# Graph kernel with five layers on one Trainium2 core: the self-loop of layer 3 is added to the adjacency itself by GpSimd, layer 0's weight product drops its fourth part, and the last two units share less

## The diff under test

- Before layer 3, GpSimd adds the identity to the diagonal 128x128 blocks of the adjacency in SBUF (`own_node`, four blocks at a time), and takes it off again before layer 4. These are sixteen operations, eight for each layer. Each waits until the previous layer's product of that column group is done; units 0 to 3 are handled after GpSimd's work for units 2 to 5, the other four together at the layer's end. The 32 products with the identity are gone. TensorE waits for `own_nodes` before the diagonal tiles.
- Layer 0's combine uses three products for a block where it used four (the low half of y times the low half of the weights is left out).
- Three small transfers of layer 1 (`x_high`) are issued ahead of the transposes of groups 4 to 7, where they came after them.
- In units 7 and 8 of layer 4, two VectorE steps are one. Unit 7's last multiplication moves to GpSimd, and unit 8 uses other parts of the buffers.
- The order of the products between the combines is shifted in layers 0, 3 and 4. The set of products stays the same.

```diff
@@ -209,6 +209,7 @@
         hi_ready = sem("hi_ready")
         t_ready = sem("t_ready")
         s_ready = sem("s_ready")
+        own_nodes = sem("own_nodes")
         stored = sem("stored")
 
 
@@ -275,6 +276,9 @@
                 for g in range(G):
                     sp.wait_ge(s_ready, layer * G + g + 1)
                     if layer == 1 and g == G // 2:
+                        sp.wait_ge(masked_ready, Q * NM * B)
+                        for first in range(3):
+                            x_high(1, first)
                         sp.wait_ge(gate_const, 4)
                     if layer > 1:
                         sp.wait_ge(combined, min(layer, 3) * G - G + g + 1)
@@ -283,11 +287,6 @@
                         .then_inc(xT_in[g], 16)
                     if layer == 2:
                         x_high(1 + (g + 3) // G, (g + 3) % G)
-                if layer == 1:
-                    sp.wait_ge(masked_ready, Q * NM * B)
-                    x_high(1, 0)
-                    x_high(1, 1)
-                    x_high(1, 2)
                 if layer == 2:
                     for g in range(3, G):
                         x_high(2, g)
@@ -299,11 +298,22 @@
 
         @block.gpsimd
         def _(pool):
-            def root(n, blocks):
+            def root(n, blocks, at=0):
 
                 pool.wait_ge(var_ready, n + 1)
-                nc.gpsimd.tensor_tensor(rstd[:, 0:blocks], stat[:, 2, 0:blocks], mhalf[:, 0:blocks], ALU.pow)\
+                nc.gpsimd.tensor_tensor(rstd[:, at:at + blocks], stat[:, 2, 0:blocks], mhalf[:, 0:blocks], ALU.pow)\
                     .then_inc(rstd_ready, 1)
+
+            def own_node(layer, g):
+
+                pool.wait_ge(y_done, (layer - 1) * G + g + 1)
+                flat = adjT[:, :, :, :].rearrange("p q j c -> p (q j c)")
+                first = (g // 2 * JB + g * B) * 2 * GC + g % 2 * GC
+                skip = 2 * GC if g else 0
+                turn = flat[:, first - skip:first - skip + B * (2 * GC + P)].rearrange("p (b c) -> p b c", b=B)[:, :, skip:skip + P]
+                nc.gpsimd.tensor_tensor(turn, turn, eye8[:, None, :].to_broadcast([P, B, P]), ALU.add if layer == 3 else ALU.subtract,
+                                        saturate=False)\
+                    .then_inc(own_nodes, 1)
 
             def split_rows(layer, g):
 
@@ -341,17 +351,25 @@
             for g in range(G):
                 split_rows(1, g)
             pool.wait_ge(dinv_ready, 2)
+            pool.wait_ge(const_ready, CONSTS)
             for layer in (2, 3, 4):
                 for g, (_, nb) in enumerate(UNITS[layer]):
                     n = Q + (layer - 2) * G + g
-                    root(n, nb)
+                    root(n, nb, nb if layer == 4 and g == len(UNITS[-1]) - 1 else 0)
                     if layer == 2 and g < G - 1:
 
                         pool.wait_ge(rstd_ready, n + 1)
                         nc.gpsimd.tensor_tensor(xrow[:, g * B:(g + 1) * B, :], zc[:, :, :],
                                                 rstd[:, 0:B, None].to_broadcast([P, B, D]), ALU.mult).then_inc(rows_ready, 1)
+                    if layer == 4 and g == len(UNITS[-1]) - 2:
+                        b0 = UNITS[-1][g][0]
+                        pool.wait_ge(rstd_ready, n + 1)
+                        nc.gpsimd.tensor_tensor(xrow[:, b0:b0 + nb, :], zc[:, 0:nb, :],
+                                                rstd[:, 0:nb, None].to_broadcast([P, nb, D]), ALU.mult).then_inc(rows_ready, 1)
                     if layer < 4:
                         split_rows(layer, g)
+                        for own in {2: [0], 3: [1], 4: [2], 5: [3], 7: [4, 5, 6, 7]}.get(g, []):
+                            own_node(layer + 1, own)
 
 
         @block.scalar
@@ -513,7 +531,7 @@
 
                 return [slice(h * blocks // 2, (h + 1) * blocks // 2) for h in range(2)]
 
-            def norm(n, z, zc, sq, dst, ready, meanwhile=None):
+            def norm(n, z, zc, sq, dst, ready, meanwhile=None, at=0):
 
 
                 H = halves(z.shape[1])
@@ -532,7 +550,7 @@
                     meanwhile()
                 dve.wait_ge(rstd_ready, n + 1)
                 blocks = z.shape[1]
-                nc.vector.tensor_tensor(dst, zc, rstd[:, 0:blocks, None].to_broadcast([P, blocks, D]), ALU.mult)\
+                nc.vector.tensor_tensor(dst, zc, rstd[:, at:at + blocks, None].to_broadcast([P, blocks, D]), ALU.mult)\
                     .then_inc(ready, 1)
 
             def take_y(layer, g):
@@ -888,20 +906,32 @@
                                                                       ALU.add))
                     if layer == 4:
                         dve.wait_ge(own_done, g + 1)
+                        at = nb if g == len(UNITS[-1]) - 1 else 0
+                        to = [slice(at + h.start, at + h.stop) for h in H]
                         both_halves(lambda h: nc.vector.scalar_tensor_tensor(
-                            out=t1[:, H[h], :], in0=rowsum(g % 2, 1)[:, H[h], :], scalar=SCALE ** -2,
+                            out=t1[:, to[h], :], in0=rowsum(g % 2, 1)[:, H[h], :], scalar=SCALE ** -2,
                             in1=xrow[:, blk, :][:, H[h], :], op0=ALU.mult, op1=ALU.add))
                         dve.wait_ge(combined, e + 1)
-                        both_halves(lambda h: nc.vector.tensor_tensor(
-                            t2[:, H[h], :], rowsum(g % 2, 0)[:, H[h], :],
-                            rdeg[:, blk][:, H[h], None].to_broadcast([P, nb // 2, D]), ALU.mult), sums_read)
-                        dve.wait_ge(sums_read, G + g + 1)
-                        both_halves(lambda h: nc.vector.tensor_tensor(z[:, H[h], :], t1[:, H[h], :], t2[:, H[h], :], ALU.add))
+                        if g >= G - 1:
+                            both_halves(lambda h: nc.vector.scalar_tensor_tensor(
+                                out=z[:, at + h, :], in0=rowsum(g % 2, 0)[:, h, :], scalar=rdeg[:, b0 + h:b0 + h + 1],
+                                in1=t1[:, at + h, :], op0=ALU.mult, op1=ALU.add))
+                        else:
+                            both_halves(lambda h: nc.vector.tensor_tensor(
+                                t2[:, H[h], :], rowsum(g % 2, 0)[:, H[h], :],
+                                rdeg[:, blk][:, H[h], None].to_broadcast([P, nb // 2, D]), ALU.mult), sums_read)
+                            dve.wait_ge(sums_read, G + g + 1)
+                            both_halves(lambda h: nc.vector.tensor_tensor(z[:, H[h], :], t1[:, H[h], :], t2[:, H[h], :], ALU.add))
                     if layer == 2 and g >= 1:
                         dve.wait_ge(rows_ready, G + g)
-                    norm(Q + (layer - 2) * G + g, z[:, 0:nb, :], zc[:, 0:nb, :], sq[:, 0:nb, :],
-                         None if layer == 2 and g < G - 1 else xrow[:, blk, :], rows_ready,
-                         messages)
+                    if layer < 4 or g < len(UNITS[-1]) - 1:
+                        held = slice(0, nb)
+                    else:
+                        held = slice(nb, 2 * nb)
+                        dve.wait_ge(rstd_ready, Q + 2 * G + g)
+                    by_pool = layer == 2 and g < G - 1 or layer == 4 and g == len(UNITS[-1]) - 2
+                    norm(Q + (layer - 2) * G + g, z[:, held, :], zc[:, held, :], sq[:, held, :],
+                         None if by_pool else xrow[:, blk, :], rows_ready, messages, held.start)
                     if layer == 4 and in_halves(4, g + 1):
                         m_lo(e + 1)
 
@@ -946,9 +976,9 @@
                     c0 = (b0 + b) * P
                     y = yT[:, g % 2, b * P:(b + 1) * P]
                     if layer == 0:
-                        for half, part in ((0, 0), (0, 1), (1, 0), (1, 1)):
+                        for half, part in ((0, 0), (0, 1), (1, 0)):
                             mm = nc.tensor.matmul(gates[0][:, 2 + g % 2, b * D:(b + 1) * D], y16[:, g % 2, half, b * P:(b + 1) * P],
-                                                  w_c16[:, part, :], start=(half == part == 0), stop=(half == part == 1))
+                                                  w_c16[:, part, :], start=(half == part == 0), stop=(half == 1))
                     if layer in (1, 2):
                         l, to = layer - 1, gates[g % 2][:, b, :]
 
@@ -1026,9 +1056,9 @@
             BETWEEN = (
...
-                {(0, 0): ((0, 19), (1, 19), (2, 19), (0, 20), (1, 20), (2, 20), (0, 21), (1, 21), (2, 21), (0, 22), (1, 22), (2, 22), (0, 23), (1, 23), (2, 23))},
...
+                {(0, 0): ((2, 19), (0, 20), (1, 20), (2, 20), (0, 21), (1, 21), (2, 21), (0, 22), (1, 22), (2, 22), (0, 23), (1, 23), (2, 23))},
             )
 
             def slot(q, s, c):
@@ -1094,16 +1124,13 @@
                 q, c0 = b0 // (2 * B), b0 % (2 * B) * P
                 cols = adjT[:, q, :, c0:c0 + nb * P]
                 for jb in range(first, last):
+                    if layer in (3, 4) and jb == b0 // B * B:
```

(66 more changed lines are left out.)

## What the kernel has to compute

```
x = layernorm(x + w(adj) @ (x @ W0) + bias)             # kernel's layer 0; w keeps the last 100 neighbours, decayed
h = relu(ggc(x, adj, ...)); h = relu(ggc(h, adj, ...))  # layers 1 and 2: m = adj @ (x @ W), gates from m and x
x = layernorm(x + h)
a = adj + eye; dinv = a.sum(1) ** -0.5                  # layer 3
x = layernorm(x + (dinv[:, None] * a * dinv[None, :]) @ x @ W2)
neigh = (adj @ x) / (adj.sum(1) + 1)                    # layer 4
x = layernorm(x + concatenate([x, neigh]) @ W3.T)
```

## Baseline

| | |
|---|---|
| median of three runs | 430.13 us (429.86 to 430.8) |
| the profiled execution's own time | 430.51 us |
| its span in the profile | 428.7 us |
| TensorE busy | 404.7 us, 94% |
| VectorE busy | 295.4 us, 69% |
| ScalarE busy | 215.1 us, 50% |
| GpSimd busy | 116.8 us, 27% |
| granted TensorE clock, mean | 0.99 |

### One profiled run, no edit

The page is one execution under the profiler, slowest core; times in us unless marked ns, Lnnn a source line. Parts: engine busy times, 40 slices in busy tenths (PEclk is TensorE's granted clock), DMA queues, the critical chain, the costliest instruction groups (busy, mean ns, idle before and its releaser), DMA issues.

```text
span 428.7 us, 6431 instructions
## 1 busy us (share of the span) xinstructions
PE 404.7 (94%) x2243; PEld 191.2 (45%) x2258; DVE 295.4 (69%) x862; ACT 215.1 (50%) x345; POOL 116.8 (27%) x154
## 2 busy tenths in 40 slices
PE   5878989999999999998999999999999999999991
PEld 2332433434344444444555555555554444445480
DVE  3377968867976787473964566776949566477773
ACT  2566788688868877506864554635222121212100
POOL 8213223231420100015231304234325434311111
PEclk9998999999999999999999999999999999999997
DMA  8999999999999994173011110000000101100000
GB/s 144 108 115 106 107 107 108 107 108 107 109 107 107 107 108 44 44 95 67 20 42 33 38 32 6 8 7 2 0 2 13 27 12 26 26 14 26 25 26 13
DMA packets 26241, 24.68 MB, mean 58 GB/s; under 512 B 14776, under 2 KB 17624, under 8 KB 26208
## 3 DMA queue, kind: packets, MB, share of 16 engines
q0 software_dynamic: 9360, 16.78, 39.1%
q1 hardware_dynamic: 16704, 7.41, 8.0%
q10 hardware_dynamic: 144, 0.07, 0.1%
HBM read 69.32 MB, written 1.06 MB: 164 GB/s over the span
## 4 chain that ended last, share of the span: by engine, by line
PE 80%; DMA 7%; DVE 4%; POOL 2%; issue 2%; ACT 1%; SPq 1%; POOLq 0%; DVEq 0%; ACTq 0%
PE Y L1099 45%; PE both L1008 15%; DMA adjT<-in_adjT 6%; PE both L987 3%; PE Y L987 3%; PE both L1015 3%; PE both L999 2%; PE Y L999 2%; PE both L959 2%; SPq L281 1%; PE both L955 1%; PE both L957 1%; POOL rstd L305 1%; POOL adjT L333 1%; DMA work<-x 1%
## 5 line engine op out<-in xcount | busy, mean ns | idle before, releaser
L1099 PE MATMUL Y<-adjT,S 128*128 128x512 fp8e4 (+1 forms) x1056 | 231.0, 373 | 0.8 <-DVE S L587 0.8
L1099 PEld LDWEIGHTS Y<-adjT,S 128*128 128x128 f16 x1056 | 101.8, 98 | 109.0 <-DVE S L587 0.9
L417 ACT ACTIVATE wgt<-both,consts 128x512 int16<-128x512 f32 x160 | 106.9, 687 | 33.6 <-PE both L1008 29.9
L305 POOL TENSOR_TENSOR rstd<-stat,mhalf 128x4 f32<-128x4 f32 (+2 forms) x29 | 35.1, 1212 | 149.1 <-DVE stat L527 149.1
L1008 PE MATMUL both<-adjT,tri 128*128 128x512 fp8e4 x160 | 61.3, 384 | 2.9 <-DMA adjT<-in_adjT 2.7
L1008 PE MATMUL both<-adjT,fix 128*128 128x512 fp8e4 x152 | 58.4, 384 | 2.3 <-ACT wgt L417 1.1
L333 POOL DMA_DIRECT2D adjT<-in_adjT x63 | 36.9, 593 | 78.8 <-DMA adjT<-in_adjT 78.8
L547 DVE SCALAR_TENSOR_TENSOR work<-Y,yT 64x512 f32<-64x512 f32 x30 | 20.8, 695 | 47.6 <-ACT yT L376 47.4
L376 ACT ACTIVATE yT<-Y 64x512 f32<-64x512 f32 x30 | 17.6, 587 | 65.2 <-PE Y L1099 41.6
L320 POOL TENSOR_TENSOR S<-work,S 128x256 f16<-128x256 f32 x24 | 18.8, 785 | 48.0 <-ACT S L401 27.4
L387 ACT ACTIVATE work<-work 64x512 f16<-64x512 f32 x30 | 18.8, 627 | 26.1 <-DVE work L547 24.6
(11 more groups left out here) (129 smaller groups left out, 477.6 us busy)
## 6 DMA issues: line engine op xcount, KB each, us to landing
adjT<-in_adjT POOLq DMA_DIRECT2D x63, 256.0 KB, 39.0
work<-x SPq DMA_DIRECT2D x16, 64.0 KB, 2.0
out_rows<-xrow SPq DMA_DIRECT2D x7, 128.0 KB, 1.9
xrow<-in_xrow SPq DMA_DIRECT2D x1, 640.0 KB, 7.2
x<-in_w_gates SPq DMA_DIRECT2D x1, 512.0 KB, 5.8
biases<-in_biases SPq DMA_DIRECT2D x1, 384.0 KB, 4.2
x<-S SPq DMA_TRANSPOSE x24, 2.4
xrow<-in_xrow SPq DMA_DIRECT2D x1, 256.0 KB, 3.6
```

The costliest lines, as they stand in the source:

```text
L305: nc.gpsimd.tensor_tensor(rstd[:, 0:blocks], stat[:, 2, 0:blocks], mhalf[:, 0:blocks], ALU.pow)\
L417: nc.scalar.activation(wgt[:, c, tiles % 2, :], V[c][:, :], ACT.Relu, bias=tile_bias[sums]).then_inc(w_ready[c], 1)
L1099: mm = nc.tensor.matmul(bank(layer, g)[:, 0:nb * P], S[layer % 2][:, jb, :], cols[:, jb, :], start=(jb == 0), stop=(jb == JB - 1), skip_gr ...
```

## Timing with the edit

Change in run time: -0.76%.

| | before | changed |
|---|---|---|
| median | 430.0 us (429.52 to 430.8, 4 runs) | 427.02 us (426.53 to 427.22, 4 runs) |
| profiled execution, its own time | 430.51 us | 426.53 us |
| its span | 428.7 us | 424.7 us |
| TensorE busy | 404.7 us | 402.8 us |
| VectorE busy | 295.4 us | 303.3 us |

The median before is taken over one execution more than in the table further up. The ratio is 0.9924, interval 0.9911 to 0.9937, so the kernel is faster by 0.76%; the medians lie 3.0 us (0.7%) apart.

A forecast was written before the change was run, and what follows sets the result against it. The prediction took TensorE to bound the kernel from 80 us on. Its terms, 1.8 + 0.5 + 1.0 + 0.7 = 4.0 us, took 430.1 to 426.1 us, with a range of 424.4 to 427.9 us.

The forecast's parts named there:

- the largest term: Layer 3: removing four identity products per unit from TensorE's chain, 0.22 us for each of eight units, saves 1.8 us.
- the three small terms: Fewer products in layer 0 (0.5 us), earlier x transfers in layer 1 (1.0 us), shorter finish in layer 4 (0.7 us).
- the self-loop: Layer 3: identity products leave TensorE for sixteen GpSimd operations of 1.6 to 2 us each, saving 1.8 us.
- Layer 0's products: Layer 0's combines: 32 fewer small products save at most 0.9 us, counted as 0.5 us because loads pace some stretches.
- The x transfers: Layer 1: earlier transfers can save the 1.4 us two combines waited, counted as 1.0 us as another wait may follow.
- The end: Layer 4, units 7 and 8: fewer VectorE steps let the last sum start when the combine is done, 0.7 us.
- The strongest way to the other side: GpSimd operations of 4 us or more delay the next layer's rows; TensorE waits 3 us at two layers, 432 us; slower 0.05.

## Review

### Why the time came out as predicted while the largest term did not

The prediction had four terms, 1.8 + 0.5 + 1.0 + 0.7 = 4.0 us, and a time of 426.1 us in a range of 424.4 to 427.9 us. The kernel went from 430.0 to 427.02 us. Direction and range held; the largest term was wrong. That the time still fell into the range is in part luck: the three small terms, 2.2 us in the sum, measured 2.8 us and made up a third of the 1.8 us that the largest term did not give.

**What made the kernel faster.** Three small parts, each tried by putting it back alone in the changed kernel. With the old end of units 7 and 8 it took 427.97 us (0.95 us more), with the fourth product in layer 0's combine 428.01 us (0.99 us more), with the x transfers behind the transposes 427.89 us (0.87 us more). Together 2.8 us of the 3.0 us, each of them uncertain by about half a microsecond. The shifted order of the products was not tried by itself. The part that is the largest in the code, the self-loop on GpSimd, gave none of it that the runs can tell: with the identity products back on TensorE and no GpSimd operations the kernel took 426.94 us. In the traces the move shortened the stretch from the end of layer 2 to the start of layer 4 by 0.40 us.

**The step that failed: the self-loop.** The prediction took 8 x 0.22 us of identity products out of the chain of waits and, because each GpSimd operation is short against units 7 us apart, counted nothing against it. The size of the operation was even overestimated: 1.6 to 2 us were expected, and it took 1.1 us (minimum, median and maximum in ns):

```profile
L314 POOL TENSOR_TENSOR adjT<-adjT,eye x16: 1092/1116/1142, 277.2 to 371.4; 128x512 fp8e4<-128x512 fp8e4 x16
```

By the Trainium skill's page "GPSIMD Engine Reference", section "Elementwise — side-by-side cycle accounting", such an operation takes about 2.6 cycles for an element; with the 1.2 GHz that the page uses this gives an estimate of 1.1 us for 512 elements, and the trace agrees.

What was missed is that some of VectorE's operations stand still meanwhile, those with both inputs in SBUF. The timeline of the changed kernel around layer 3's first combine: GpSimd, VectorE, and the chain of waits (start, us, what):

```profile
313.32 4.25 POOL L314 TENSOR_TENSOR adjT<-adjT,eye 128x512 fp8e4<-128x512 fp8e4 x4
```

```profile
315.11 0.69 DVE L565 SCALAR_TENSOR_TENSOR work<-Y,yT 64x512 f32<-64x512 f32 x1 [3.70 <-ACT yT L394]
316.50 1.62 DVE L571 TENSOR_TENSOR work<-work 64x512 f16<-64x512 f32 x1 [0.69 <-ACT work L405]
```

```profile
315.84 0.64 ACT work L405
316.48 0.02 issue
316.50 1.63 DVE work L571
318.13 0.14 issue
318.27 0.19 PE both L993
```

The group of four ends at 313.32 + 4.25 = 317.57 us. The split at L571, both of whose inputs are in SBUF, starts at 316.50 us and takes 1.62 us instead of 0.69: it gets through 0.55 us after GpSimd is done. The operation at L565 runs in the middle of the same group and takes its usual 0.69 us; one of its inputs is in PSUM. The same pair shows up at the start of layer 4, 0.69 us and 1.20 us beside a group that ends at 372.51 us:

```profile
370.47 0.69 DVE L565 SCALAR_TENSOR_TENSOR work<-Y,yT 64x512 f32<-64x512 f32 x1 [3.61 <-ACT yT L394]
371.86 1.20 DVE L571 TENSOR_TENSOR work<-work 64x512 f16<-64x512 f32 x1 [0.69 <-ACT work L405]
```

The single operations in the middle of a layer meet a step of the norm:

```profile
336.09 0.47 DVE L539 TENSOR_REDUCE stat<-work 128x2 f32<-128x128 f32 x2
336.48 1.47 DVE L540 SCALAR_TENSOR_TENSOR work<-stat,work 128x128 f32<-128x128 f32 x2
336.66 1.14 POOL L314 TENSOR_TENSOR adjT<-adjT,eye 128x512 fp8e4<-128x512 fp8e4 x1
```

The Trainium skill's page "SBUF — State Buffer", section "Who interferes with whom", states that a VectorE instruction with two SBUF inputs contends with a GpSimd instruction that reads SBUF, and that one with at most one SBUF input, outside the two-port modes, does not. By that rule, the trace agrees: L571 and L540 (two inputs in SBUF) are held, and L565 (one in PSUM) is not.

VectorE is busy for 8.6 us more in the changed kernel than in the one with identity products and no GpSimd operations (303.3 against 294.7 us). Seven of the eight single GpSimd operations met the step L540, 0.9 us each; one met the last step of a gated unit, 0.9 us; the two groups of four met only L571, 1.4 us together. Of this, 1.26 us reached TensorE between the end of layer 2 and the start of layer 4. Without the GpSimd operations and without the identity products the kernel took 425.49 us, so the operations cost 1.5 us; the identity products, added to the same kernel, cost as much (426.94 - 425.49 = 1.45 us). The trade was even.

**Where such an operation stands decides its price.** With the group of four at layer 2's end spread over layer 3 the kernel took 429.62 us, 2.6 us more than the changed one, and lost nearly the whole gain. Four combines waited 2.8 us for VectorE there. The changed kernel's placement lets 1.3 us of VectorE's 8.6 us through to TensorE. In the spread one, the combines behind two single hold-ups of 1.0 us waited 0.48 and 0.95 us, and those behind two double hold-ups of 1.9 us waited 0.70 us each. The spread kernel had been expected to be 0.3 to 0.6 us faster than the changed one: its first combine was indeed 0.3 us earlier, but the slack of the units after it had been overestimated.

**Layer 0's products.** Counted at 0.5 us, measured 0.99 us by the medians, which is the full price of 32 products of 0.029 us (0.93 us), and 0.70 us in the trace. So the discount for stretches paced by loads looks too large. The runs with the fourth product spread from 427.08 to 428.73 us and do not settle its size.

**The x transfers.** Counted at 1.0 us out of a wait of 1.4 us, measured 0.87 us. The wait fell to 0.4 us in the trace.

**The end.** Counted at 0.7 us, measured 0.95 us by the medians and 1.4 us by the profiled spans. The mechanism was the predicted one: the last sum starts 0.04 us after the last combine and not 1.14 us after it. The term was undersized against its own rows: the lag was 1.14 us and went to 0.04 us, and the fused sum is 0.11 us longer than the plain one (0.47 against 0.36 us), which leaves 1.0 us.

**The strongest way to the other side** was GpSimd operations of 4 us or more that make GpSimd's own work late. They took 1.1 us. TensorE did wait for GpSimd's split rows at the start of layer 4, but the delay came through VectorE: behind a single operation GpSimd was idle for 1.22 us before its next root, waiting for VectorE's held step L540. The timeline of the changed kernel there:

```profile
357.90 1.47 DVE L540 SCALAR_TENSOR_TENSOR work<-stat,work 128x128 f32<-128x128 f32 x2
358.08 1.14 POOL L314 TENSOR_TENSOR adjT<-adjT,eye 128x512 fp8e4<-128x512 fp8e4 x1
...
360.44 1.51 POOL L304 TENSOR_TENSOR rstd<-stat,mhalf 128x4 f32<-128x4 f32 x1 [1.22 <-DVE stat L545]
...
363.18 0.80 POOL L330 TENSOR_TENSOR S<-work,S 128x256 f16<-128x256 f32 x1
364.03 4.27 PE L1131 MATMUL Y<-adjT,S 128*128 128x512 fp8e4 x19 [0.25 <-POOL S L330]
```

**Where the 1.26 us went.** Between the end of layer 2 and the start of layer 4 TensorE's products start every 0.216 us. The changed kernel has six longer steps there, 1.37 us over in all; the kernel before has one, 0.13 us over, and the kernel with identity products and no GpSimd operations has none. The first combine of layer 3, behind the group of four, accounts for 0.31 us, and a combine 14 us later for 0.14 us. The other four, 0.92 us, stand behind single operations: two are at the first products of layer 3 (0.32 us), behind a single operation from 300.16 to 301.30 us that lengthened VectorE's steps there, one at the last combine of layer 3 (0.18 us), and the largest at the start of layer 4, shown above (0.63 us from the product at 363.40 us to the one at 364.03 us, 0.41 us over). So single operations cost more than the group of four. What stays open is whether each of these steps would go with the hold-up ahead of it, for none was taken out by itself.

### What to carry to other kernels

The work moved here from a full engine to an idle one was paid for on a third, VectorE. Before moving an elementwise operation to GpSimd, list the VectorE operations with two SBUF inputs that run at that time, and add the rest of the GpSimd operation to each that leads to a combine or to the next layer's rows. Look at each stage's VectorE slack before choosing the slot, for the same sixteen operations cost 1.5 us in one placement and 4.1 us in another (429.62 - 425.49). Small items read straight from a wait line or from the lag behind the last matmul (0.9 to 1.0 us each here) were worth more than the larger rewrite.

### What the runs showed of the hardware

A GpSimd operation on fp8 with two SBUF inputs takes 1.1 us for 512 elements, beside 0.81 us for 256 elements with 32-bit and 16-bit inputs. A VectorE operation of 0.69 us with both inputs in SBUF, started as such a GpSimd operation started, took 1.62 us, which is the whole GpSimd operation and 0.55 us more. One of the same length with one input in PSUM took its usual 0.69 us beside the same operations. Where two GpSimd operations followed each other at once (337.89 to 340.13 us in the spread placement), a held VectorE operation ended at 339.18 us, 0.15 us after the first of them, and the next VectorE operation was held by the second: VectorE was kept back by one of them at a time and not by the whole row. A broadcast statistic of 2 values for a partition counts as an SBUF input as well: L540 reads it beside the rows, and a pair of these went from 0.48 to 1.47 us.
